# Float32 embeddings ahead of the loop, constants' products on TensorE, two transposes of X on TensorE and the last graph in halves, in a two-layer graph kernel

## The chip, the cores and the metric

The kernel runs on one core of a Trainium2 chip. The metric is device time in microseconds. Three runs of the kernel before took 383.33, 384.19 and 385.52 us, median 384.19. One further execution was profiled: 383.39 us, of which the span from the first to the last instruction is 381.6 us.

## The reference, cut to what matters

There are 32 graphs of 256 nodes with 256 features. Each goes through two attention layers, and nothing passes from graph to graph.

```
def L0(x, A, w, a):                       # layer 0
    y = x @ w;  s = y @ a
    E = s[:, None] + s[None, :];  E = tanh(E / 8) * 8;  E = where(E >= 0, E, 0.1 * E)
    E = exp(E) * A;  E = E / E.sum(-1) * A.sum(-1)
    return E @ x @ w
def L1(X, A, Wv, bv, aw, ab, Wk, bk):      # layer 1
    Xw = X @ Wv + bv;  sj = Xw @ aw[:256];  si = Xw @ aw[256:]
    P = A * exp(leaky_relu(sj[None, :] + si[:, None] + ab, 0.2));  P = P / (P.sum(-1) + 1e-12)
    H = 0
    for k in range(3): H = H + X @ Wk[k] + bk[k];  X = P @ X
    return relu(H)
x = layernorm(x + L0(x, adj, w, a))
x = layernorm(x + L1(x, adj, Wv, bv, aw, ab, Wk, bk))
```

## The kernel before, in words

A graph's matrices lie on 128 partitions in two row groups (t) and two feature groups (c). Every engine has its own program: an ahead-of-loop list of steps (`straight`), a loop of three rounds of eight turns (`steady`, 24 turns), and a closing list. A step is named with a graph's number, counted from the end of the batch in the closing list (-1 is the last graph); each engine works its list strictly in order and waits on semaphores that count graphs. There is no planner in the code: the orders are written out. In the loop a turn works on several graphs at once: TensorE does `weights1`, `hop1`, `weights0`, `embed`, `hop2`, `weights2`, `attend0`, each for another graph. Graphs 0 to 5 get through `attend0` ahead of the loop, graphs 6 and 7 are embedded there.

The path of a graph is: `embed` (x @ w with a column for s) -> `s0_column` (DVE) -> s as a row on all partitions -> `tanh` (ACT) -> `leaky0` (DVE) -> `exp_0` (ACT) -> `times_adj0` (POOL) -> `attend0` (PE) -> `residual0`, `stats0`, `moments0` (DVE) -> `std0` (POOL) -> `norm0`, `high` (ACT) -> `low` (DVE) -> transposed X -> `weights2`, `weights1`, `weights0` (PE, float16 in a high and a low part, three products) -> `s1_columns` (DVE) -> row of s1 -> `z`, `leaky1`, `exp_1`, `times_adj1` -> `hop1` -> `add_V1` -> `hop2` -> `residual1`, `relu_add`, `stats1`, `moments1` (DVE) -> `std1` (POOL) -> `finish`, `store` (ACT).

- `embed` (L319 to L331) takes x transposed in two reduced parts, `xT_high` made by ACT (L539) and `xT_low` by POOL (L642), and w in two, `w_high` (L534) and `w_low` (DVE, L682): three products for each c and t.
- The row of s comes in two ways. For graphs 0 to 3 in layer 0 and for 0, 1 and the last four in layer 1 DVE makes diagonals (L864) and TensorE spreads them with a matrix of ones (L396, L405). For all others SP sends the columns to DRAM (`pair_row`) and reads the row back on all partitions (`pair_all`, `spread_pair`). `send_pair(g)` (L291) carries both the s0 of graph g and the s1 of graph g - 4, so that it waits for both; graph 4 has `send_s0`.
- X16 is transposed by a DMA that SP issues (`turn`, L278), for every graph.
- Constants: v = Wv @ aw is made by DVE products with a row sum (L688, L690) out of `wv`, `aw_all`, `bv_all`, which ACT's queue loads after w has landed (L460 to L464). `largest_entries`, `top_of_all`, `scales` find powers of two for the float16 parts, with `turn_top` and `spread_top` on TensorE.
- `stay_warm(20)` (L431) is 20 idle products of TensorE, while nothing has landed.
- The last graph's rows go through L831, L840, L777, L785, POOL's L621 to L629, ACT's L555 and one store (L561), both row groups in every step.

The core of `embed` and of the transposing DMA:

```
for xp, wp in ((xT_high, w_high), (xT_high, w_low), (xT_low, w_high)):
    last = nc.tensor.matmul(bank[:, t, 0:D + 2], xp[:, g.half, c, t:N:T], wp[:, c, :],
...
sp.dma_start_transpose(XT[:, g.slot].rearrange("p k t c n -> p (k t c) n"),
                       X16[:, g.slot].rearrange("p k t d -> p (k t d)"))
```

## Time and profile before

| | value |
|---|---|
| median of three runs | 384.19 us |
| profiled execution | 383.39 us, span 381.6 us |
| PE busy | 359.4 us, 94% of the span |
| DVE, ACT, POOL busy | 316.9, 274.0, 224.7 us |
| mean granted clock of TensorE | 0.979 |
| DMA | 60.24 MB, mean 158 GB/s |

PE is TensorE's products and PEld its weight loads, which overlap them; DVE is VectorE, ACT ScalarE, POOL GpSimd, SP the engine that issues most transfers. A name with a q at its end (ACTq) is the engine's sequencer, issuing a transfer. A float32 product stands in the trace as two records. The difference of 1.8 us between the profiled time and the span lies outside the instructions. The granted clock has two levels in this trace's rows, 1.2 and 2.4 GHz; a value between them is a stretch that holds both.

### The profile page before, as it was taken

Reading aid. Unit: us, or ns where it says so; the run is one execution under the profiler, and the core shown is the slowest. Engines: PE = TensorE matmul, PEld = TensorE weight load, DVE = VectorE, ACT = ScalarE, POOL = GpSimd, SP = SyncE. Lnnn points to the kernel's source line nnn. Section 1 sums busy time; section 2 is a strip of 40 time slices with the busy share of each in tenths; the row PEclk is TensorE's granted clock in tenths of the full one; section 3 lists DMA queues with packets and bytes.
Section 4 is the critical chain, followed back from the end, with each engine's and each line's share of the span. In section 5 each row is a group of like instructions: output and inputs, shape, how many; then the busy total and the mean of one; then the engine's idle time right before and its main releaser. Section 6 shows DMA issues by size and latency. Waiting matters only on the chain.

```text
span 381.6 us, 8099 instructions
## 1 busy us (share of the span) xinstructions
PE 359.4 (94%) x2387; PEld 317.8 (83%) x2387; DVE 316.9 (83%) x921; ACT 274.0 (72%) x614; POOL 224.7 (59%) x366
## 2 busy tenths in 40 slices
PE   8585898999999999999999999999999999999991
PEld 7574687888888888888888888888888888888981
DVE  0499667889989888889898988889888988988784
ACT  0587675877787887878868787778868778566433
POOL 1448262667765766666666566666657574473542
PEclk9899699999999999999999999999999999999997
DMA  6952719865556667666656655566664634431012
GB/s 240 394 207 46 203 27 217 224 188 142 159 166 199 180 177 188 184 160 170 189 148 143 194 179 188 174 188 180 166 178 107 182 74 134 122 74 29 19 66 110
DMA packets 70550, 60.24 MB, mean 158 GB/s; under 512 B 44672, under 2 KB 46208, under 8 KB 70528
## 3 DMA queue, kind: packets, MB, share of 16 engines
q1 hardware_dynamic: 64144, 49.62, 49.1%
q10 hardware_dynamic: 6384, 10.36, 7.3%
q8 instruction: 10, 0.16, 0.2%
q14 instruction: 12, 0.10, 0.1%
HBM read 43.12 MB, written 8.45 MB: 135 GB/s over the span
## 4 chain that ended last, share of the span: by engine, by line
PE 85%; DMA 4%; ACT 3%; DVE 2%; POOL 2%; issue 2%; ACTq 1%; POOLq 0%; SPq 0%
PE p L351 21%; PE pX L378 14%; PE pU L388 14%; PE pY L341 14%; PE pX L351 10%; PE pY L328 10%; DMA w_a<-in_w 1%; DMA pair_all<-pair_row 1%; DMA pair_row<-scores 1%; POOL xT_low L642 1%; POOL E L648 1%; PE pS L405 1%; ACT res L555 1%; ACTq L468 0%; DVE X L763 0%
## 5 line engine op out<-in xcount | busy, mean ns | idle before, releaser
L351 PE MATMUL p<-Wh,XT 128*128 128x256 f16 x512 | 94.6, 272 | 0.0
L648 POOL TENSOR_TENSOR E<-E,adj_in 128x512 f32<-128x512 f32 x32 | 40.8, 1276 | 53.8 <-ACT E L498 53.8
L351 PE MATMUL p<-Wl,XT 128*128 128x256 f16 x256 | 69.6, 272 | 0.0
L341 PE MATMUL pY<-y,E 128*128 128x257 f32 x248 | 61.4, 391 | 5.0 <-POOL E L648 3.8
L378 PE MATMUL pX<-G,E 128*128 128x257 f32 x256 | 61.1, 381 | 0.0
L388 PE MATMUL pU<-U,E 128*128 128x256 f32 x256 | 60.5, 379 | 0.0
L652 POOL TENSOR_TENSOR E<-E,adj_in 128x512 f32<-128x512 f32 x32 | 45.4, 1418 | 24.9 <-ACT E L525 24.9
L642 POOL TENSOR_TENSOR xT_low<-xT_in,xT_high 128x512 fp32r<-128x512 f32 x32 | 49.5, 1548 | 16.8 <-ACT xT_high L539 16.8
L555 ACT ACTIVATE res<-H,shift,rstd 128x256 f32<-128x256 f32 x64 | 34.8, 592 | 33.3 <-POOL shift L629 33.1
L341 PEld LDWEIGHTS pY<-y,E 128*128 128x128 f32 x248 | 47.1, 200 | 10.6 <-POOL E L648 4.3
L351 PEld LDWEIGHTS p<-Wh,XT 128*128 128x128 f16 x512 | 49.7, 97 | 7.2
L378 PEld LDWEIGHTS pX<-G,E 128*128 128x128 f32 x256 | 47.9, 196 | 4.9 <-POOL E L652 0.4
L388 PEld LDWEIGHTS pU<-U,E 128*128 128x128 f32 x256 | 48.1, 196 | 4.0
L492 ACT ACTIVATE X<-X,shift,rstd 128x256 f32<-128x256 f32 x64 | 34.9, 594 | 22.3 <-POOL shift L629 22.2
L351 PE MATMUL pX<-Wh,XT 128*128 128x258 f16 x256 | 47.5, 273 | 0.3 <-DMA XT<-X 0.3
L815 DVE SCALAR_TENSOR_TENSOR X<-X 128x512 f16<-128x512 f32 x32 | 37.7, 1177 | 12.1 <-ACT X L529 12.1
L625 POOL TENSOR_TENSOR rstd<-var,minus_half 128x2 f32<-128x2 f32 x64 | 44.3, 692 | 0.0
L328 PE MATMUL pY<-w_high,xT_high 128*128 128x258 f32 x120 | 37.5, 312 | 7.0 <-DVE w_low L682 5.0
L621 POOL TENSOR_TENSOR var<-mv,eps 128x2 f32<-128x2 f32 x64 | 15.3, 239 | 47.4 <-DVE mv L785 47.1
L328 PE MATMUL pY<-w_high,xT_low 128*128 128x258 f32 x120 | 35.0, 292 | 0.0
L351 PE MATMUL pX<-Wl,XT 128*128 128x258 f16 x128 | 34.9, 272 | 0.0
L328 PE MATMUL pY<-w_low,xT_high 128*128 128x258 f32 x120 | 34.5, 287 | 0.0
(107 smaller groups left out, 762.4 us busy)
## 6 DMA issues: line engine op xcount, KB each, us to landing
xT_in<-in_xT SPq DMA_DIRECT2D x32, 256.0 KB, 5.5
adj_rows<-in_adj SPq DMA_DIRECT2D x32, 256.0 KB, 6.1
adj_in<-in_adjT SPq DMA_DIRECT2D x32, 256.0 KB, 6.0
x_in<-in_x SPq DMA_DIRECT2D x32, 256.0 KB, 5.8
result<-res ACTq DMA_DIRECT2D x32, 256.0 KB, 2.7
pair_all<-pair_row SPq DMA_DIRECT2D x28, 256.0 KB, 5.1
W<-in_Wk ACTq DMA_DIRECT2D x1, 768.0 KB, 13.2
XT<-X SPq DMA_TRANSPOSE x32, 3.1
```

What stands on the lines that cost most here:

```text
L328: last = nc.tensor.matmul(bank[:, t, 0:D + 2], xp[:, g.half, c, t:N:T], wp[:, c, :], start=(n == 0), stop=(n == 3 * C - 1))
L341: last = nc.tensor.matmul(bank[:, t, 0:D + 1], E0[:, g.slot, j, t:N:T], y[:, g.slot, j, :], start=(j == 0), stop=(j == T - 1))
L351: last = nc.tensor.matmul(bank[:, t, 0:hi - lo], XT[:, g.slot, xp, t, c, :], wp[:, c, lo:hi], start=(n == 0), stop=(n == 3 * C - 1))
L378: last = nc.tensor.matmul(pX[:, t, 0:D + 1], E1[:, g.slot, j, t:N:T], G[:, g.slot, j, :], start=(j == 0), stop=(j == T - 1))
L388: last = nc.tensor.matmul(pU[:, t, :], E1[:, g.slot, j, t:N:T], U[:, g.slot, j, :], start=(j == 0), stop=(j == T - 1))
L492: last = nc.scalar.activation(X1[:, g.place, t, :], X1[:, g.place, t, :], ACT.Identity, bias=shift0[:, g.slot, t:t + 1], scale=rstd0[:, g. ...
L555: last = nc.scalar.activation(res[:, g.slot, t, :], H[:, g.slot, t, :], ACT.Identity, bias=shift1[:, g.slot, t:t + 1], scale=rstd1[:, g.sl ...
L625: nc.gpsimd.tensor_tensor(rstd[:, g.slot], var[:, g.slot], minus_half[:, :], ALU.pow)\
L642: nc.gpsimd.tensor_tensor(xT_low[:, g.half], xT_in[:, g.slot], xT_high[:, g.half].bitcast(F32), ALU.subtract).then_inc(xT_low_ready, 1)
L648: nc.gpsimd.tensor_tensor(E0[:, g.slot], E0[:, g.slot], adj_in[:, g.place], ALU.mult).then_inc(E0_ready, 1)
L652: nc.gpsimd.tensor_tensor(E1[:, g.slot], E1[:, g.slot], adj_in[:, g.place], ALU.mult).then_inc(E1_ready, 1)
L815: nc.vector.scalar_tensor_tensor(out=X16[:, g.slot, 1], in0=X1[:, g.place], scalar=X_SCALE, in1=X16[:, g.slot, 0], op0=ALU.mult, op1=ALU.s ...
```

## The change

- `embed` of graphs 0 to 7 uses one full float32 product for each c and t, straight from the loaded `xT_in` and `w_a` (257 columns). Their `high_xT` and `low_xT` steps are gone; `w_high` and `w_low` are made later, `w_low` by POOL, and are needed from the loop on. The loads of xT wait for `embedded` instead of `xT_low`.
- v and the bias sum come from six small float32 products of TensorE (`weigh_v`) into PSUM, out of Wv transposed and aw, bv as columns (prepared on the host by layout only); DVE makes one small product and a copy (`keep_v`). The loads are issued when POOL's constants are ready, not when w has landed.
- X of graphs 0 and 1 is transposed by TensorE, eight 128 x 128 float16 blocks each (`turn_first`), and copied to SBUF by ACT (`keep_XT`). `turn` begins at graph 2.
- The diagonals are made by ACT instead of DVE. `stay_warm` has 17 products.
- The last graph's `hop2` signals each row group, and DVE, POOL, ACT and SP's store take the two row groups one after the other.
- The lists ahead of the loop and behind it are reordered on every engine. The loop's own lists are unchanged.

```diff
-            done(eng, xT_low_ready, g, -SLOTS)
+            done(eng, embedded, g, -SLOTS)
...
+                    sp.wait_ge(half_res, t + 1)
+                    sp.dma_start(rows[:, t, :], res[:, g.slot, t, :]).then_inc(last_stored, 16)
...
-                      (next_rows, 4), (next_xT, 6), (next_xT, 7), (next_rows, 5), (send_s0, 4), (next_x, 4),
-                      (turn, 0), (next_x, 5), (next_rows, 6), (next_adj, 4), (turn, 1)))
+                      (next_rows, 4), (next_rows, 5), (next_x, 4), (next_xT, 6), (next_adj, 4), (next_rows, 6),
+                      (next_xT, 7), (send_s0, 4), (next_x, 5)))
...
+                if isinstance(g.number, int):
+                    landed(pe, xT_landed, g)
+                else:
+                    done(pe, xT_low_ready, g, -FIRST)
                 freed(pe, g, bank_sem, ahead)
                 bank = embed_bank(g)
+                if isinstance(g.number, int):
+                    for t in range(T):
+                        for c in range(C):
+                            last = nc.tensor.matmul(bank[:, t, 0:D + 1], xT_in[:, g.slot, c, t:N:T],
+                                                    w_a[:, c, 0:D + 1], start=(c == 0), stop=(c == C - 1))
+                    last.then_inc(embedded, 1)
+                    return
...
+                for k in range(2):
+                    for t in range(T):
+                        for c in range(C):
+                            last = nc.tensor.transpose(turn_bank[:, (k * T + t) * C + c, :],
+                                                       X16[:, g.slot, k, t, c * P:(c + 1) * P], identity16[:, :])
+                last.then_inc(turned_first, 1)
...
+                if isinstance(g.number, int) and g.number < TURNED:
+                    done(pe, XT_kept, g)
+                else:
+                    landed(pe, turned, g, 1 if g.slot < TURNED else 0)
...
+                        last = nc.tensor.matmul(half_banks[t], E1[:, g.slot, j, t:N:T], U[:, g.slot, j, :],
+                                                start=(j == 0), stop=(j == T - 1))
+                    last.then_inc(half_hopped, 1)
...
+                for c in range(C):
+                    for o in range(C):
+                        nc.tensor.matmul(v_bank[:, c, :], wvT[:, o, c * P:(c + 1) * P], aw_column[:, o, :],
+                                         start=(o == 0), stop=(o == C - 1))
+                for o in range(C):
+                    last = nc.tensor.matmul(v_bank[:, C, :], ones[:, :], bv_aw[:, o, :],
+                                            start=(o == 0), stop=(o == C - 1))
+                last.then_inc(v_weighed, 1)
...
+            stay_warm(17)
+            pe.wait_ge(identity16_ready, 1)
+            pe.wait_ge(wa_ready, 1)
             straight(((embed, 0, None), (embed, 1, None), (spread_s0, 0, None), (embed, 2, y_kept, -2),
-                      (embed, 3, y_kept, -2), (spread_s0, 1, None), (attend0, 0), (spread_s0, 2, None),
-                      (turn_top, 0, tanh0, 0), (spread_s0, 3, None), (attend0, 1), (embed, 4, h_ready, -4),
-                      (spread_top, 0, top_scaled, 0), (attend0, 2), (embed, 5), (attend0, 3), (need_W10, None),
-                      (weights1, 0, tanh0, 2), (need_W2, None), (weights2, 0, h_ready, 1), (embed, 6),
-                      (weights0, 0, tanh0, 1), (spread_s1, 0, up_ready, 0), (weights2, 1, G_kept, -1), (weights1, 1),
-                      (weights2, 2, G_kept, -1), (attend0, 4), (hop1, 0), (spread_s1, 1, z1, -1), (embed, 7),
-                      (hop2, 0, tanh0, 3), (weights2, 3), (weights1, 2), (attend0, 5)))
+                      (spread_s0, 1, None), (weigh_v, 0, None), (embed, 3, y_kept, -2), (attend0, 0),
+                      (turn_top, 0, tanh0, 0), (spread_s0, 2, None), (attend0, 1), (spread_top, 0, top_scaled, 0),
+                      (embed, 4, h_ready, -4), (spread_s0, 3, v_kept, -3), (attend0, 2), (embed, 5),
+                      (turn_first, 0, tanh0, 2), (attend0, 3), (need_W10, None), (weights0, 0, tanh0, 1),
+                      (turn_first, 1, XT_kept, -1), (need_W2, None), (weights2, 0, h_ready, 1), (embed, 6),
+                      (weights1, 0, XT_kept, 1), (weights2, 1, G_kept, -1), (spread_s1, 0, up_ready, 0),
+                      (weights1, 1), (attend0, 4), (weights2, 2, G_kept, -1), (weights1, 2), (spread_s1, 1, z1, -1),
+                      (hop1, 0), (embed, 7), (hop2, 0, tanh0, 3), (weights2, 3), (attend0, 5), (need_w_parts, None)))
             steady(pe, ((weights1, 5), (hop1, 7), (weights0, 7), (embed, 0), (hop2, 7), (weights2, 4), (attend0, 2)))
...
-            act.wait_ge(ld_w, 16)
-            act.dma_start(wv[:, :, :], Wv.rearrange("(c p) o -> p c o", p=P)).then_inc(ld_const, 16)
-            act.dma_start(aw_all[:, :, :], aw.rearrange("(s d) o -> o s d", s=2).to_broadcast([P, 2, D]))\
-                .then_inc(ld_const, 16)
-            act.dma_start(bv_all[:, :], bv[None, :].to_broadcast([P, D])).then_inc(ld_const, 16)
+            act.wait_ge(id_step, 8)
+            act.dma_start(wvT[:, :, :], WvT.rearrange("(c p) d -> p c d", p=P)).then_inc(ld_const, 16)
+            act.dma_start(aw_column[:, :, :], aw_columns).then_inc(ld_const, 16)
+            act.dma_start(bv_column[:, :], bv_columns).then_inc(ld_const, 16)
...
+                nc.scalar.activation(XT[:, g.slot].rearrange("p k t c n -> p (k t c) n"), turn_bank, ACT.Copy)\
+                    .then_inc(XT_kept, 1)
+
+            def make_diagonal(target, column, ready):
+                act.wait_ge(id_step, 8)
+                for t in range(T):
+                    last = nc.scalar.activation(target[:, t, :], identity32[:, :], ACT.Copy, scale=column[:, t:t + 1])
+                last.then_inc(ready, 1)
...
+            straight(((sum_adj, 0), (diagonal_s0, 0), (keep_y, 0), (diagonal_s0, 1), (tanh_first, 0), (keep_y, 1),
+                      (keep_y, 2), (tanh_first, 1), (exp_0, 0), (sum_adj, 1), (high_w, None), (exp_0, 1),
+                      (diagonal_s0, 2), (keep_y, 3), (tanh_first, 2), (sum_adj, 2), (diagonal_s0, 3), (exp_0, 2),
+                      (sum_adj, 3), (keep_y, 4), (tanh_first, 3), (high_W10, None), (high_W2, None), (norm0, 0),
+                      (high, 0), (exp_0, 3), (norm0, 1), (keep_y, 5), (keep_XT, 0), (high, 1), (norm0, 2), (high, 2),
+                      (keep_XT, 1), (sum_adj, 4), (tanh, 4), (keep_G, 0), (diagonal_s1, 0), (exp_0, 4), (keep_V1, 0),
+                      (norm0, 3), (keep_y, 6), (z_spread, 0), (high, 3), (keep_G, 1), (keep_V1, 1), (exp_1, 0),
+                      (diagonal_s1, 1), (keep_G, 2), (z_spread, 1), (sum_adj, 5), (tanh, 5), (exp_0, 5), (norm0, 4),
+                      (keep_y, 7), (high, 4), (exp_1, 1)))
...
-            straight(((low_xT, 0), (low_xT, 1), (low_xT, 2), (low_xT, 3), (times_adj0, 0), (times_adj0, 1),
-                      (low_xT, 4), (std0, 0), (times_adj0, 2), (low_xT, 5), (std0, 1), (times_adj0, 3), (std0, 2),
-                      (low_xT, 6), (std0, 3), (sum_bias, None), (times_adj0, 4), (times_adj1, 0), (low_xT, 7)))
+            straight(((times_adj0, 0), (times_adj0, 1), (times_adj0, 2), (std0, 0), (sum_bias, None), (std0, 1),
+                      (times_adj0, 3), (std0, 2), (std0, 3), (low_w, None), (times_adj0, 4), (times_adj1, 0)))
...
+            def half_rows(g, t):
+
+                dve.wait_ge(half_hopped, t + 1)
+                done(dve, V0_kept, g)
+                done(dve, res_ready, g, -SLOTS)
+                nc.vector.scalar_tensor_tensor(out=H[:, g.slot, t, :], in0=half_banks[t], scalar=r1[:, g.slot, t:t + 1],
+                                               in1=V0[:, g.slot, t, :], op0=ALU.mult, op1=ALU.add).then_inc(half_H, 1)
...
+            straight(((bias_products, None), (s0_column, 0), (s0_column, 1), (s0_column, 2), (leaky0, 0), (leaky0, 1),
+                      (keep_v, None), (largest_entries, None), (s0_column, 3), (residual0, 0), (top_of_all, None),
+                      (leaky0, 2), (stats0, 0), (residual0, 1), (s0_column, 4), (moments0, 0), (scales, None),
+                      (stats0, 1), (leaky0, 3), (moments0, 1), (residual0, 2), (low_W10, None), (low, 0),
+                      (s0_column, 5), (stats0, 2), (moments0, 2), (low_W2, None), (low, 1), (residual0, 3), (low, 2),
+                      (stats0, 3), (s1_columns, 0), (moments0, 3), (leaky0, 4), (s0_column, 6), (need_b_sum, None),
+                      (keep_V0, 0), (s1_columns, 1), (leaky1, 0), (low, 3), (s1_columns, 2), (residual0, 4),
+                      (stats0, 4), (moments0, 4), (add_V1, 0), (leaky0, 5), (leaky1, 1), (s0_column, 7),
+                      (residual1, 0), (relu_add, 0), (low, 4), (s1_columns, 3), (stats1, 0), (residual0, 5),
+                      (moments1, 0)))
```

## Rows read from the trace of the kernel before

**Rows 1.** Stages of the span: window, length, each engine's busy time (instructions), clock, DMA.

```profile
0.00:13.85 13.85, 7.65 (x41) 7.49 (x41) 2.19 (x6) 3.75 (x8) 2.96 (x14) 1.00 0.80 288
13.85:24.37 10.52, 9.07 (x57) 8.47 (x57) 7.74 (x23) 5.74 (x15) 4.96 (x4) 0.84 1.01 379
24.37:40.46 16.09, 10.91 (x60) 9.33 (x60) 14.13 (x49) 13.12 (x31) 10.98 (x17) 0.93 0.33 67
40.46:51.84 11.38, 11.38 (x74) 9.62 (x75) 6.55 (x22) 7.86 (x18) 4.24 (x7) 0.80 0.45 118
51.84:67.76 15.92, 14.69 (x96) 12.33 (x95) 12.75 (x33) 10.38 (x24) 7.34 (x9) 1.00 0.74 170
67.76:322.85 255.09, 255.09 (x1731) 226.00 (x1730) 227.12 (x647) 202.60 (x461) 168.01 (x265) 1.00 0.62 169
322.85:373.52 50.67, 50.66 (x336) 44.55 (x334) 43.86 (x135) 28.39 (x58) 23.48 (x44) 1.00 0.24 62
373.52:381.60 8.08, 0.00 (x0) 0.00 (x0) 2.62 (x11) 2.18 (x4) 2.69 (x8) 0.65 0.28 108
```

**Rows 2.** Chain that ended last, ahead of the loop: start, length, what.

```profile
0.74 5.06 DMA w_a<-in_w
...
9.92 1.28 ACT L539
...
13.85 2.65 PE pY L328 x12
...
40.46 3.77 PE pY L341 x8
...
50.06 0.45 PE pS L405 x4
...
52.26 4.25 DMA pair_row<-scores
...
56.53 4.66 DMA pair_all<-pair_row
...
61.21 0.91 ACT E L484 x2
...
63.91 0.53 ACT E L498
...
65.91 2.01 PE pY L341 x8
```

**Rows 3.** The same chain inside the loop: a `weights2`, an `attend0`, an `embed`.

```profile
75.49 1.32 PE pX L351 x12
76.81 1.75 PE pY L341 x8
...
82.92 1.46 PE pY L328 x12
```

**Rows 4.** Groups of the whole span: count, busy us, mean ns, idle before, releaser.

```profile
L434 PE MATMUL pU<-ones 128*128 128x128 f32 x40 | 7.6, 381 | 1.2 <-POOL G L607 1.2
L688 DVE CUSTOM_DVE_ANT_0 res<-wv,aw_all 128x256 f32<-128x256 f32 x4 | 3.6, 946 | 0.0
L648 POOL TENSOR_TENSOR E<-E,adj_in 128x512 f32<-128x512 f32 x32 | 40.8, 1276 | 53.8 <-ACT E L498 53.8
```

**Rows 5.** Groups of the whole span that bear on the transposes.

```profile
L413 PE MATMUL pS<-identity,top 128*4 128x128 f32 x1 | 0.3, 273 | 0.0
L351 PEld LDWEIGHTS p<-Wh,XT 128*128 128x128 f16 x512 | 49.7, 97 | 7.2
```

**Rows 6.** Timeline of the last graph's tail: start, length, engine, line.

```profile
373.55 0.88 DVE L831 SCALAR_TENSOR_TENSOR H<-pU,r,V 128x256 f32<-128x256 f32 x2
...
376.09 0.15 DVE L785 BATCH_NORM_AGGREGATE mv<-bn 128x2 f32<-128x6 f32 x1
...
377.95 1.09 ACT L555 ACTIVATE res<-H,shift,rstd 128x256 f32<-128x256 f32 x2 [0.47 <-POOL shift L629]
379.07 0.34 ACTq L561 DMA_DIRECT2D result<-res  x1
```

More of the change, by code:

```diff
@@ L22 @@
 FIRST = 8
+TURNED = 2
 EPS = 1e-5
@@ L390, in hop2, with hop2_halves @@
                 last.then_inc(hopped2, 1)
+            def hop2_halves(g, bank_sem=H_ready, ahead=-1):
+                done(pe, U_ready, g)
+                freed(pe, g, bank_sem, ahead)
+                for t in range(T):
+                    for j in range(T):
+                        last = nc.tensor.matmul(half_banks[t], E1[:, g.slot, j, t:N:T], U[:, g.slot, j, :],
+                                                start=(j == 0), stop=(j == T - 1))
+                    last.then_inc(half_hopped, 1)
             def spread_s0(g, bank_sem, ahead=0):
@@ L448, in _ @@
-            steady(pe, ((weights1, 5), (hop1, 7), (weights0, 7), (embed, 0), (hop2, 7), (weights2, 4), (attend0, 2)))
-            straight(((weights1, -5), (weights0, -7), (hop1, -7), (weights0, -6), (attend0, -2, h_ready, -1),
-                      (weights2, -4), (weights0, -5), (hop2, -7), (hop1, -6), (weights1, -4),
-                      (attend0, -1, h_ready, -1), (hop2, -6), (weights2, -3), (spread_s1, -4, z1, -27),
-                      (weights0, -4), (hop1, -5), (weights1, -3), (spread_s1, -3, z1, -1), (weights2, -2), (hop2, -5),
-                      (hop1, -4), (weights1, -2), (spread_s1, -2, z1, -1), (weights0, -3), (weights2, -1), (hop2, -4),
-                      (hop1, -3), (spread_s1, -1, z1, -1), (weights0, -2), (hop1, -2, U_ready, -1), (hop2, -3),
-                      (weights1, -1), (hop1, -1, U_ready, -1), (hop2, -2), (weights0, -1), (hop2, -1)), B)
+                      (spread_s0, 1, None), (weigh_v, 0, None), (embed, 3, y_kept, -2), (attend0, 0),
@@ new lines, in _ @@
+                      (weights1, 1), (attend0, 4), (weights2, 2, G_kept, -1), (weights1, 2), (spread_s1, 1, z1, -1),
+                      (hop1, 0), (embed, 7), (hop2, 0, tanh0, 3), (weights2, 3), (attend0, 5), (need_w_parts, None)))
+            steady(pe, ((weights1, 5), (hop1, 7), (weights0, 7), (embed, 0), (hop2, 7), (weights2, 4), (attend0, 2)))
+            straight(((weights0, -7), (hop1, -7), (weights0, -6), (weights1, -5), (weights2, -4),
+                      (attend0, -2, h_ready, -1), (weights0, -5), (hop2, -7), (hop1, -6), (weights0, -4),
+                      (weights1, -4), (attend0, -1, h_ready, -1), (spread_s1, -4, z1, -27), (weights2, -3),
+                      (hop2, -6), (hop1, -5), (weights0, -3), (spread_s1, -3, z1, -1), (weights1, -3), (weights2, -2),
+                      (hop2, -5), (hop1, -4), (spread_s1, -2, z1, -1), (weights0, -2), (weights2, -1), (hop2, -4),
+                      (hop1, -3), (weights1, -2), (spread_s1, -1, z1, -1), (hop1, -2, U_ready, -1), (hop2, -3),
+                      (weights1, -1), (hop1, -1, U_ready, -1), (hop2, -2), (weights0, -1), (hop2_halves, -1)), B)
@@ L841, in relu_add, with last_rows @@
                                                op0=ALU.max, op1=ALU.add).then_inc(relu_added, 1)
+            def half_rows(g, t):
[4 more added lines that the diff above has]
+                                               in1=V0[:, g.slot, t, :], op0=ALU.mult, op1=ALU.add).then_inc(half_H, 1)
+                dve.wait_ge(half_H, t + 1)
+                done(dve, X1_ready, g)
+                nc.vector.scalar_tensor_tensor(out=H[:, g.slot, t, :], in0=H[:, g.slot, t, :], scalar=0.0,
+                                               in1=X1[:, g.place, t, :], op0=ALU.max, op1=ALU.add)\
+                    .then_inc(half_added, 1)
+                dve.wait_ge(half_added, t + 1)
+                nc.vector.bn_stats(bn1[:, g.slot, t, :], H[:, g.slot, t, :]).then_inc(half_bn, 1)
+                dve.wait_ge(half_bn, t + 1)
+                nc.vector.memset(waiter1[:, g.slot], 0.0)
+                nc.vector.bn_aggr(mv1[:, g.slot, t, :], bn1[:, g.slot, t, :]).then_inc(half_mv, 1)
+            def last_rows(g):
+                for t in range(T):
+                    half_rows(g, t)
             def stats1(g):
@@ L859, in s1_columns @@
                                                op0=ALU.mult, op1=ALU.add).then_inc(s1_ready, 1)
-            def make_diagonal(target, column, ready):
-                dve.wait_ge(id_step, 8)
-                for t in range(T):
-                    last = nc.vector.tensor_scalar(target[:, t, :], identity32[:, :], column[:, t:t + 1], None,
-                                                   ALU.mult)
-                last.then_inc(ready, 1)
-            def diagonal_s0(g):
-                done(dve, s0_ready, g)
-                make_diagonal(diagonal0[:, g.number], scores[:, g.slot, 2], diagonal0_ready)
```

207 lines of the change are left out of this document (116 added, 91 removed).

## The prediction

> **What bounds the kernel now.** I read the busy time stage by stage first [rows 1]. It shows three parts. Behind 67.76 us TensorE has no idle time: 255.09 us busy of 255.09 in the loop and 50.66 of 50.67 in the closing list, at clock 1.00. In these 306 us a step of another engine can't be saved; only TensorE's work or a new wait would move them, and the change leaves that work as it is. Ahead of the loop TensorE is busy for 7.65 + 9.07 + 10.91 + 11.38 + 14.69 = 53.70 us of 67.76, part of it useless (the warm-up products, 7.65) and part at the low clock (0.84, 0.93 and 0.80 in three stages). The last 8.08 us are the last graph's tail, without TensorE. So the change can win ahead of the loop, and a little in the tail.
>
> Then I followed the chain of waits ahead of the loop [rows 2]. w lands at 5.80. ScalarE does its first function at 9.92, since it issues constants' transfers until then, and a table load of 1.28 stands ahead of the reduced parts; TensorE embeds graph 0 at 13.85 only. Graph by graph the chain comes back through ScalarE, GpSimd and VectorE until `attend0`(3), which starts at 40.46 and takes 3.77 us; the same step takes 1.75 in the loop [rows 3], so the clock was at its lower level, 1.2 GHz, behind a stage in which TensorE worked 10.91 of 16.09 us [rows 1]. From 40.46 to 51.84 TensorE is busy throughout. At 51.84 `weights2`(1) is done, and what follows is a path of transfers: `send_pair`(5) 4.25 us from 52.26, `spread_pair`(5) 4.66 from 56.53, `tanh`(5) at 61.21, `exp_0` at 63.91, `attend0`(5) at 65.91.
>
> **The change, part by part.** All of it against the profiled execution of 383.39 us. I walk the new lists in order and give each milestone.
>
> *Start, 13.85 to 7.8.* `embed`(0) needs w_a with its column, xT of graph 0 and the end of the warm-up. w lands at 5.80 [rows 2]; the two small sums behind it lie within VectorE's 2.19 us of that stage [rows 1], so about 6.7. The warm-up starts after 1.2 us of idle time and its 40 records take 7.65 [rows 1, 4]; 34 records take 6.5, to 7.75. The embedding no longer waits for ScalarE, whose first function was at 9.92, nor for the two low parts. xT(0)'s landing is hidden before; it is issued right behind w, and at 288 GB/s mean in that stage [rows 1] its 0.26 MB cost 0.9 us behind w, so 6.7. Constants' loads (0.26 + 0.77 + 0.38 MB) now share the DMA with it from 2 us on; half the rate would make it 7.6. I take 7.8: 6.05 us gained (between 4 and 6.1).
>
> *Graphs 0 to 3, 10.52 to 9.1.* A full float32 embedding has four products of 257 columns, the form of `attend0`: 1.75 us against 1.46 for the reduced one [rows 3], 0.29 more, eight times 2.3 us in all. In this stage: embed(0), embed(1) 3.5, a spread 0.45, embed(2) 1.75, a spread 0.45 [rows 2, 3], to 13.95; then `tanh`(1) 0.91, which stands ahead of `exp_0`(0) in ScalarE's list, exp 0.53 [rows 2], GpSimd 1.28 [rows 4], handoffs 0.2: attend0(0) at 16.9 where it was 24.37. ScalarE's diagonals are new: two functions of 128 columns cannot cost more than tanh's two of 256, 0.91, and not less than nothing; they run beside the embeddings. The constants' products, 4 of 946 ns on VectorE in the trace, stood ahead of `leaky0`(0); their six float32 products on TensorE come between two embeddings, below one spread (0.45) each way. 1.4 us gained (0 to 2.5).
>
> *attend0(0) to attend0(3), 16.09 stays.* VectorE is busy for 14.13 of 16.09 us there [rows 1]. By the new lists its order is residual0(0), top_of_all, leaky0(2), stats0(0), residual0(1), moments0(0), scales, stats0(1), leaky0(3), residual0(2), and `embed`(5) waits for residual0(2). Hardly anything of VectorE's work of this stage is removed (the diagonals of graphs 2 and 3, at most 0.9), and ScalarE takes two diagonals for two reductions. So TensorE keeps a gap of some 3 us ahead of embed(5), and I price the stage at no gain (-1.5 to +2). attend0(3) at 33.0.
>
> *attend0(3) to the end of weights2(1), 11.38 to 9.6.* New list: attend0 1.75, weights0, weights2, weights1, weights2 each 1.32, embed 1.75, and `turn_first`(1) [rows 3]. Eight transposes of float16: the trace has one transpose of 273 ns, whose record overlaps its neighbours, and float16 weight loads of 97 ns [rows 5]; loads and products are pipelined, so between 8 x 0.097 = 0.8 and 8 x 0.273 = 2.2 us. I take 0.8. `turn_first`(0) lies in the gap ahead of attend0(3). Sum 9.6, if the clock is high. The transposing DMA and its landing go off this path (weights1(0) had its input by then anyway). What is late next: keep_XT(1), one ScalarE function of 1024 columns, about 1.1 us from tanh's 0.91 for 512, beside embed(6). 1.8 us gained (-1.5 to +2).
>
> The trace has the transpose at 273 ns with other products beside it [rows 5]. The Trainium skill, VectorE: DVE Perf Modes, section The three transpose paths, gives 390 ns for a 128 x 128 transpose on TensorE in bfloat16; estimated from that page, 16 of them in a row would be 6.2 us, where the sum above has 1.6, and the gain would be 4.6 us less (rival 2).
>
> *weights2(1) to the end of attend0(5), 15.92 to 14.9.* The path by transfers stays: 0.4, 4.25, 4.66 and tanh 0.91 [rows 2]. Behind tanh(5) ScalarE did three other steps until 63.91, 1.79 us; now exp_0(5) stands directly behind it and waits for leaky0(5) alone, bounded by 0.88 for two halves of the same width on VectorE [rows 6]. That is 0.9 to 1.0 less: 13.1 instead of 14.07. TensorE's own work in that time, two spreads, four `weights`, attend0(4), hop1(0), embed(7), hop2(0), is 0.9 + 5.3 + 7.0 = 13.2, the same. With attend0(5) 1.75: 14.9. 1.0 gained (0 to 1.5); neither a faster path nor a faster engine alone brings more.
>
> *Loop and closing list: 0.* The loop's lists are the same. In the closing list TensorE does the same work in another order, all covered before; `spread_s1`(-1) comes one `weights` (1.3 us) nearer to hop1(-1), and the diagonals move to ScalarE, 28.39 of 50.67 us busy [rows 1]. 0, and at worst 1.5 us of gaps.
>
> *Tail, 8.08 to 7.7.* Before: VectorE from 373.55 to 376.24, ScalarE's two functions to 379.04, the store from 379.07 to 381.6 [rows 6]. Now the first half is ready 0.87 us ahead of hop2's end, but VectorE still has graph -2's statistics and moments, so it starts at about +0.2. Each half's four steps wait for one another: half of 2.7 us of work and four handoffs, some 1.6 each, so the second half is at +3.4 where both were at +2.7. GpSimd +4.8, one ScalarE function +5.4 instead of two at +5.5; the store is half as long and takes 2.2 of the 2.5: 7.7. 0.4 gained (-0.5 to +1.3).
>
> **Sum.** 6.05 + 1.4 + 0 + 1.8 + 1.0 + 0 + 0.4 = 10.65: 383.39 - 10.65 = 372.7. The median of the runs is 0.8 above the profiled execution, so 373.5.
>
> **Rivals.**
>
> 1. *The clock falls again, or the start is bound by loads.* Before it was at 0.93 and 0.80 in two stages behind gaps [rows 1]; the gap ahead of embed(5) stays. Then attend0(3) and what follows run at 1.2 GHz as they did: attend0's 3.77 against 1.75 is 2.0, and about 1.2 more with the steps beside it (0.20 of 11.38 us is 2.3 at least). For it: the same gap in the same place. Against: no long gap precedes the first embedding now, and busy shares rise. In the trace the clock was low behind the stages with idle time. The Trainium skill, TensorE: Matmul & The Clock Gate, section PE-mode transpose, says that transposes do not count as activity for the clock; `turn_first`(0) would then leave the gap as idle as it was. Time: 373.5 + 3 = 376.5. The same holds for loads that come late, at 379 GB/s and a DMA share of 1.01 already [rows 1]: 1.4 MB of constants ahead of the graphs' data cost up to 1.4/0.38 = 3.7 us.
>
> 2. *The transposes don't overlap.* Then each takes the record's 273 ns [rows 5] and a group 2.2 us; `turn_first`(0) lies in the gap, `turn_first`(1) on the path: 1.4 us more, 374.9, which is inside the forecast's own range. For it: products of 128 columns have no long stream to hide a weight load. Against: loads of 97 ns.
>
> 3. *VectorE follows more closely than I walk it.* TensorE's whole work ahead of the loop is 8 x 1.75 (embed) + 8 x 1.32 + 6 x 1.75 + 3.5 + six spreads 2.7 + transposes 1.6 + small ones 0.8 = 43.7 us from 7.8, so that the loop could start at 51.5 instead of 67.76. That is 16.3, with the tail 366.7 + 0.8 = 367.5. Against: the gap ahead of embed(5) and the path by transfers. A part of it gives 368 to 371.
>
> 4. *The front moves, the loop's start doesn't.* If the loads or `send_pair`(5), one in-order queue on SP, held the old times, only the tail and the last stage would gain: 381 to 384. For it only that SP's queue waits for many things; each of them is earlier now.
>
> 5. *Slower, by the loop.* The load of xT(g) waits for embedded(g - 4) instead of xT_low(g - 4). The loop has no idle time at all; a wait of 0.45 us in each of 24 turns would give back 10.8 us, and from there the kernel is slower: 385 at 0.5 us. Against: SP reaches this load only behind `send_pair`(g - 3), which waits for weights2(g - 7), a step of a later turn than embed(g - 4), so more than a turn (10.6 us) of cover.
>
> **Chances.** Forecast (371 to 375.5) 0.38; rival 1 (375.5 to 379) 0.26; rival 2 0.12; rival 3 (below 371) 0.16; rival 4 0.05; rival 5 0.03. Range 368.5 to 379: it leaves out part of rival 3 and rivals 4 and 5, under 0.2. About 0.5% (1.9 us) is what a measurement can tell from no change. Faster by more 0.94, within 0.03, slower 0.03.
>
> **What would show it.** embed(0) starts near 7.8; attend0(0) near 17 and attend0(3) near 33, with a gap of about 3 us ahead of embed(5); PE busy share 1.00 from the loop's first step, which starts near 57.5, to hop2(-1) 306 us later; eight transposes within 1 us; the tail at 7.7. Wrong it is where the clock is below 1 between 25 and 45 us, where a transposes' group takes over 2 us, or where the loop shows idle time on TensorE.

## The result and the profile after

The changed kernel takes 372.85 us in the median of four runs (372.14 to 374.83), beside 383.76 for the kernel before (381.36 to 385.52, four runs). The ratio is 0.9728 with a 95% interval of 0.9662 to 0.9794: about 2.7% faster. Run again on another occasion it took 372.96 (six runs), ratio 0.972 (0.9681 to 0.9759). The forecast was 373.5 in a range of 368.5 to 379.

The profiled execution took 374.83 us with a span of 372.8. Its stages are cut at the steps of [rows 1]: the first embedding, `attend0`(0), `attend0`(3), the end of `weights2`(1) and the loop's first step; the last two cuts lie 0.5 us ahead of the steps that [rows 1] has there, the end of the loop and the end of the last product. The columns are window, length, busy time of PE, PEld, DVE, ACT and POOL, granted clock, DMA share and GB/s.

```profile
0.00:7.32 7.32, 6.08 (x35) 6.08 (x35) 1.06 (x6) 1.28 (x1) 1.03 (x12) 1.00 0.69 177
7.32:17.43 10.11, 9.69 (x55) 8.30 (x53) 2.97 (x8) 7.13 (x22) 1.27 (x1) 1.00 1.01 363
17.43:32.37 14.94, 11.82 (x60) 9.33 (x59) 13.33 (x48) 12.32 (x32) 8.81 (x13) 1.00 0.87 275
32.37:41.85 9.48, 9.48 (x74) 8.36 (x75) 5.90 (x20) 8.55 (x19) 5.40 (x10) 1.00 0.21 44
41.85:59.15 17.30, 15.09 (x97) 12.88 (x97) 9.78 (x27) 11.63 (x27) 4.75 (x8) 1.00 0.68 163
59.15:314.25 255.10, 254.99 (x1728) 225.87 (x1727) 226.40 (x647) 200.77 (x456) 167.31 (x265) 1.00 0.61 171
314.25:364.90 50.65, 50.65 (x338) 44.73 (x337) 41.40 (x127) 32.79 (x72) 22.78 (x44) 1.00 0.22 58
364.90:372.80 7.90, 0.52 (x3) 0.12 (x1) 3.53 (x15) 2.29 (x4) 3.22 (x12) 0.67 0.19 66
```

Against [rows 1] the five stages ahead of the loop change by -6.53, -0.41, -1.15, -1.90 and +1.38 us. From there on, cut at the same steps as before (59.15, 314.76 and 365.43 us), the loop takes 255.61 us where it took 255.09, the closing list 50.67 as before, and the tail 7.37 where it took 8.08: +0.52, 0.00 and -0.71. Together that is -8.8, the difference of the spans. Of it 6.9 us are won before `attend0`(0) starts. The granted clock is 1.00 ahead of the loop where it was 0.84, 0.93 and 0.80 in three stages. The one stage that became clearly longer is the one with the path by transfers.

The chain of waits ahead of the loop (start, length, what) shows it, beside [rows 2]:

```profile
3.27 7.08 DMA ab_all<-in_ab
...
17.69 1.87 DVE top L813 x3
...
26.26 2.01 ACT Wh L665 x4
...
32.37 2.01 PE pY L371 x8
...
35.70 0.45 PE p L393 x8
...
44.05 2.75 SPq L266
...
47.48 5.92 DMA pair_all<-pair_row
...
57.33 1.98 PE pY L371 x8
```

The first line is the smallest load of all, `ab_all` (0.5 KB), which was issued behind three others of its queue and landed at 10.35; VectorE's `bias_products` waited for it, and `s0_column`(0) stood behind. `attend0`(3) at 32.37 takes the short time. The eight transposes of a graph take 0.45 us. Then SP spends 2.75 us on issuing one load between `send_pair`(5) and `spread_pair`(5), and the spread row takes 5.92 us to land where it took 4.66.

The same stretch of the chain in the second profile of this kernel (span 370.9), without the long issue:

```profile
42.63 4.05 DMA pair_row<-scores
...
46.70 4.82 DMA pair_all<-pair_row
...
51.54 0.92 ACT E L555 x2
...
55.45 1.98 PE pY L371 x8
```

### The profile page after: what moved, and what is told of

Its sections match the earlier page's. It is cut to its first block, busy times and chain, and to the rows that moved or that the text cites. A ratio compares the mean times of both kernels' runs of the same rounds, so it can differ in the third digit from the quotient of the medians.

```text
span 372.8 us, 8072 instructions
## 1 busy us (share of the span) xinstructions
PE 358.3 (96%) x2377; PEld 315.7 (85%) x2377; DVE 304.4 (82%) x893; ACT 276.8 (74%) x628; POOL 214.6 (58%) x363
## 4 chain that ended last, share of the span: by engine, by line
PE 86%; DMA 3%; DVE 3%; ACT 3%; SPq 1%; POOL 1%; issue 1%; ACTq 0%; POOLq 0%
PE p L381 21%; PE pX L426 15%; PE pU L436 14%; PE pY L371 13%; PE pX L381 11%; PE pY L358 9%; DMA ab_all<-in_ab 2%; DMA pair_all<-pair_row 2%; PE pY L350 1%; SPq L266 1%; ACT E L555 1%; ACT Wh L665 1%; ACT X L563 1%; PE pX L371 1%; DVE top L813 1%
## 5 line engine op out<-in xcount | busy, mean ns | idle before, releaser
L770 POOL TENSOR_TENSOR E<-E,adj_in 128x512 f32<-128x512 f32 x32 | 41.3, 1290 | 67.2 <-ACT E L569 67.2
L371 PE MATMUL pY<-y,E 128*128 128x257 f32 x248 | 59.6, 382 | 2.4 <-ACT y L633 1.8
L436 PE MATMUL pU<-U,E 128*128 128x256 f32 x248 | 58.6, 379 | 0.0
L645 ACT ACTIVATE res<-H,shift,rstd 128x256 f32<-128x256 f32 x62 | 33.8, 592 | 32.4 <-POOL shift L730 32.4
L774 POOL TENSOR_TENSOR E<-E,adj_in 128x512 f32<-128x512 f32 x32 | 46.0, 1439 | 19.7 <-ACT E L596 19.7
L436 PEld LDWEIGHTS pU<-U,E 128*128 128x128 f32 x248 | 46.5, 196 | 3.8
L722 POOL TENSOR_TENSOR var<-mv,eps 128x2 f32<-128x2 f32 x63 | 14.1, 224 | 57.7 <-DVE mv L898 57.3
L764 POOL TENSOR_TENSOR xT_low<-xT_in,xT_high 128x512 fp32r<-128x512 f32 x24 | 38.7, 1615 | 0.0
L381 PEld LDWEIGHTS p<-Wl,XT 128*128 128x128 f16 x256 | 24.7, 97 | 9.3
L637 ACT ACTIVATE G<-pX,down 128x512 f32<-128x512 f32 x32 | 22.0, 686 | 12.1 <-DVE scores L992 12.1
L358 PE MATMUL pY<-w_high,xT_high 128*128 128x258 f32 x96 | 29.4, 306 | 0.0
```

The lines of the kernel that those rows point to most:

```text
L371: last = nc.tensor.matmul(bank[:, t, 0:D + 1], E0[:, g.slot, j, t:N:T], y[:, g.slot, j, :], start=(j == 0), stop=(j == T - 1))
L381: last = nc.tensor.matmul(bank[:, t, 0:hi - lo], XT[:, g.slot, xp, t, c, :], wp[:, c, lo:hi], start=(n == 0), stop=(n == 3 * C - 1))
L436: last = nc.tensor.matmul(pU[:, t, :], E1[:, g.slot, j, t:N:T], U[:, g.slot, j, :], start=(j == 0), stop=(j == T - 1))
L645: last = nc.scalar.activation(res[:, g.slot, t, :], H[:, g.slot, t, :], ACT.Identity, bias=shift1[:, g.slot, t:t + 1], scale=rstd1[:, g.sl ...
L764: nc.gpsimd.tensor_tensor(xT_low[:, g.half], xT_in[:, g.slot], xT_high[:, g.half].bitcast(F32), ALU.subtract).then_inc(xT_low_ready, 1)
L770: nc.gpsimd.tensor_tensor(E0[:, g.slot], E0[:, g.slot], adj_in[:, g.place], ALU.mult).then_inc(E0_ready, 1)
```

## The experiments

Each ratio is to the kernel before, run beside it on the same chip. The kernels have five to twelve runs each. The changed kernel itself ran in one group, with `tail_whole`, `dma_turns` and `f32_alone`; the other variants of it ran in later groups on another chip, so they are compared with it by these ratios, and a difference of their medians to its 372.96 us is only as good as that.

**The changed kernel again.** No edit.

> The changed kernel itself, once more. In its first trace SP took 2.75 us to issue one load (adj_in, at 44.05 us) between send_pair(5) and spread_pair(5), where the others take 0.33 to 0.45, and tanh(5) waited for it. Theory A: that is an accident of the profiled execution, which took 374.83 us where three others took 372.14 to 373.23; then this trace has no such issue, pair_all is sent about 2 us earlier, the loop starts near 57 and the span is 370 to 371. Rival B: the stall belongs to the kernel (it comes where SP enters its loop); then it is here again, with a span near 372.8.

Measured: 372.96 us (372.64 to 373.42), span of the profile 370.9. No long issue: theory A by this run. But `tail_whole` and `f32_loads` below have an issue of 2.76 and 2.51 us at the same step, and `dma_turns` one of 1.91 at the load of xT; the ten other traces have none above 0.9 us there, though six of the fourteen have one of 1.0 to 1.7 us in a later turn of SP's loop, up to 75 us. The profile has an instruction queue, q8: its one transfer between 38 and 48 us took 1.5% of the 16 engines' time in the changed kernel with the long issue, and 0.6% without; it took 1.5% in `tail_whole` and 1.4% in `f32_loads`. So the long issue comes and goes from one execution to the next, in several kernels, and goes together with a slow instruction transfer; that this one causes it was not tried. From the start of `send_pair`(5) to the landing of the spread row it is 53.40 - 42.29 = 11.1 us with it and 51.52 - 42.63 = 8.9 without. Half of the 2.2 us is the later issue of the row; the other half is its landing, 5.92 us for 4.82. In `tail_whole`, whose issue was as long, the row landed in 4.53 us and the way took 9.7.

**One part alone: float32 embeddings in the kernel before.**

```diff
+                            last = nc.tensor.matmul(bank[:, t, 0:D + 1], xT_in[:, g.slot, c, t:N:T],
+                                                    w_a[:, c, 0:D + 1], start=(c == 0), stop=(c == C - 1))
...
-            straight(((high_xT, 0), (high_w, None), (high_xT, 1), (sum_adj, 0), (high_xT, 2), (keep_y, 0),
+            straight(((sum_adj, 0), (keep_y, 0),
```

> The kernel before with one part of the change alone: full float32 embeddings of graphs 0 to 7 out of the loaded xT and w_a, without their xT_high and xT_low; w_high and w_low made later. Lists otherwise as before. Theory A: the front gives the most: embed(0) at about 9 (the 20 warm-up products) instead of 13.85, and GpSimd and ScalarE lose 10.8 and 5 us of work ahead of the loop, against 2.3 us more of products: 5 to 7 us gained, 377 to 379. Rival B: the front's gain is lost again in the stage between attend0(0) and attend0(3), where VectorE was busy 14.13 of 16.09 us with the old constants' products and diagonals: 1 to 3 us gained, 381 to 383.

Measured: 382.08 us (380.30 to 383.04) beside 383.73, ratio 0.9943 (0.9914 to 0.9973). Rival B's size, but not by its mechanism. `embed`(0) started at 7.69 us, 6.2 us earlier than before; at `attend0`(0) (21.78) 2.6 us of that were left, and at `attend0`(3) (39.98) 0.5. VectorE was not full ahead of `attend0`(0); it waited, as the idle times ahead of its steps show (timeline of VectorE; start, length, step, and in brackets the idle time before and what ended it):

```profile
16.00 0.43 DVE L701 CUSTOM_DVE_ANT_0 res<-wv,aw_all 128x256 f32<-128x256 f32 x1 [5.68 <-DMA ab_all<-in_ab]
21.69 1.87 DVE L716 TENSOR_REDUCE top<-W 128x1 f32<-128x512 f32 x3 [2.14 <-DMA W<-in_Wk]
```

The constants' loads, issued behind the landing of w, held VectorE, and with it the graphs that were embedded earlier. The clock took its part: `embed`(3), behind a gap of 3.42 us on TensorE, took 3.04 us, and `embed`(5), behind one of 1.97, took 3.44, where a full float32 embedding takes 1.75 to 2.0 at the high clock.

**The same, with the constants' loads issued at once.**

```diff
-            act.wait_ge(ld_w, 16)
             act.dma_start(wv[:, :, :], Wv.rearrange("(c p) o -> p c o", p=P)).then_inc(ld_const, 16)
```

> f32_alone (the kernel before with float32 embeddings of graphs 0 to 7), and the constants' loads issued at once instead of behind the landing of w. f32_alone gained 1.7 us by the medians, though embed(0) started 5 us earlier: VectorE waited for the constants until 16.0 and for W until 21.7 us. Theory A: the loads held the front's gain; issued 5 us earlier they land 4 to 6 us earlier, and 3 to 5 us more are gained, 377 to 379. Rival B: the DMA is saturated from 6 us on, so loads that come earlier push xT, adj_in and the rows back by the same bytes; under 1.5 us more, 380.5 or above.

Measured: 376.45 us (375.79 to 379.07), ratio 0.9841 (0.9808 to 0.9875). Theory A. One line less is worth 5.6 us by the medians on top of the embeddings' 1.7 (each against the before of its own group, 383.64 and 383.73: 7.2 in all). The largest-entries step starts at 16.42 instead of 21.69 us, and `attend0`(3) at 34.31 instead of 39.98. Some 2.5 of these 5.7 us are the clock: `embed`(3) took 2.01 and `embed`(5) 1.98 us here. These two edits make up 7.2 of the change's 10.8 us; the changed kernel has them in another form, with fewer bytes in the constants' loads and a short wait ahead of them. The early loads without the float32 embeddings were not run. In the kernel before, VectorE's constants' products stood without a wait [rows 4], so the loads held nothing there yet, and little is to be expected from them alone.

**The transposes by DMA again.**

```diff
-TURNED = 2
+TURNED = 0
...
-                      (next_xT, 7), (send_s0, 4), (next_x, 5)))
+                      (next_xT, 7), (send_s0, 4), (next_x, 5), (turn, 0), (turn, 1)))
```

> The changed kernel with X of graphs 0 and 1 transposed by SP's DMA again (turn 0 and 1 behind next_x(5)), no TensorE transposes and no keep_XT. Theory A: two costs come back: the landing of the transposed parts (3 to 5 us behind low(0) and low(1)), so that weights0(0) and weights2(1) wait, and spread_pair(4) behind both on SP's queue, from 29.7 to 36 us, so tanh(4) at 40 waits about 2 us. It takes back 0.9 us of transposes. Sum 2 to 4 us slower, 374.5 to 376.5. Rival B: both lie beside attend0(3) and embed(6); within 0.7 us of the changed kernel.

Measured: 374.30 us (374.10 to 375.35), ratio 0.9762 (0.9722 to 0.9801), 1.3 us above the changed kernel in the same group; between both. Its chain of waits shows the mechanism of theory A at a lower price: SP's transpose, then the spread row of graph 4 behind it on the same queue, then `keep_G` and `weights2`(1).

```profile
33.74 1.23 SPq L295
...
36.01 3.67 DMA pair_all<-pair_row
...
40.12 0.49 ACT E L555
40.61 0.58 ACT G L637
...
41.33 1.49 PE pX L381 x12
```

**The last graph in whole.**

```diff
-                      (weights1, -1), (hop1, -1, U_ready, -1), (hop2, -2), (weights0, -1), (hop2_halves, -1)), B)
+                      (weights1, -1), (hop1, -1, U_ready, -1), (hop2, -2), (weights0, -1), (hop2, -1)), B)
```

> The changed kernel with the last graph's hop2, statistics and store in whole, as before; all else as changed. Theory: in the traces the tail behind the last product is 8.1 us before and 7.4 after, so the time rises by 0.7 us (0.3 to 1.2), to about 373.5. Rival: the halves' handoffs cost what the overlap wins (VectorE's second half ended 0.5 us later than a whole one would), and the time stays within 0.2 us.

Measured: 373.33 us (373.20 to 373.94), ratio 0.9731 (0.9693 to 0.977), 0.4 us above the changed kernel, with overlapping intervals. In the traces the last product ends at 363.66 of 371.7 here (8.0 us) and at 365.43 of 372.8 in the changed kernel (7.4). The halves are worth 0.7 us in the traces; the runs' 0.4 can't be told from nothing.

**The diagonals on VectorE again.**

```diff
-            straight(((sum_adj, 0), (diagonal_s0, 0), (keep_y, 0), (diagonal_s0, 1), (tanh_first, 0), (keep_y, 1),
+            straight(((sum_adj, 0), (keep_y, 0), (tanh_first, 0), (keep_y, 1),
```

> The changed kernel with all ten diagonals on VectorE again, each right behind its column. Theory: VectorE, busy 13.3 of 14.9 us between attend0(0) and attend0(3), takes 0.9 us more there (graphs 2 and 3), and the handoffs to ScalarE go off the path of graphs 0 and 1; between 0.5 us faster and 1 us slower, 372.5 to 374. Rival: the diagonals on VectorE push the whole chain of columns and leaky products; 1.5 to 2.5 us slower.

Measured: 372.29 us (372.03 to 372.46), ratio 0.9714 (0.9686 to 0.9742). No loss: this part of the change earns nothing that can be measured.

**The constants' products on VectorE again,** with the early loads.

```diff
-            straight(((bias_products, None), (s0_column, 0), (s0_column, 1), (s0_column, 2), (leaky0, 0), (leaky0, 1),
+            straight(((s0_column, 0), (s0_column, 1), (products_sj, None), (s0_column, 2), (leaky0, 0), (products_si, None), (leaky0, 1),
```

> The changed kernel with v and the bias made by VectorE's six products with a row sum again (and the wide loads of Wv, aw, bv, 0.38 MB more), issued early as in the changed kernel; no weigh_v, no keep_v. Theory A: VectorE has 6 x 0.42 = 2.5 us more to do ahead of largest_entries, where it was idle for about 6 us before 16 us, less keep_v's 1.4; with the loads' 0.38 MB at 389 GB/s (1.0 us) in front of everything else: 0.5 to 1.5 us slower, 373.2 to 374.2. Rival B: nothing, since the products fall into VectorE's idle time: within 0.3 us.

Measured: 373.38 us (372.11 to 373.62), ratio 0.973 (0.9693 to 0.9767). The median would be theory A, but the interval holds the changed kernel's own ratio. This kernel also has its constants' step behind the first two columns, as the next one has it, and against that one (372.18) it is 1.2 us slower, with overlapping intervals too. So TensorE's `weigh_v` is worth between nothing and 1.2 us, less than the time at which the constants' loads are issued.

**bias_products moved,** the wait for `ab_all` out of the way of the first columns.

```diff
-            straight(((bias_products, None), (s0_column, 0), (s0_column, 1), (s0_column, 2), (leaky0, 0), (leaky0, 1),
+            straight(((s0_column, 0), (s0_column, 1), (bias_products, None), (s0_column, 2), (leaky0, 0), (leaky0, 1),
```

> The changed kernel with one step moved: VectorE's bias_products behind s0_column(0) and s0_column(1). In the changed kernel's trace the first step waits until 10.35 us for the smallest constants' load (ab_all), and s0_column(0) stands behind it, 1.2 us after embed(0) has ended. Theory: spread_s0(0) goes at 10.97, right behind embed(1), instead of 11.39; 0.4 us less in all (0.2 to 0.6), 372.5. Rival: ScalarE's diagonals, keep_y and tanh are the bound there, or the stage behind it waits for VectorE; no change.

Measured: 372.18 us (371.91 to 373.05), ratio 0.9715 (0.9686 to 0.9744), 0.05% from the changed kernel's: no change. The front did become earlier, with 9.33 us from `embed`(0) to `attend0`(0) where the changed kernel's two profiles have 10.11 and 9.54, but `attend0`(3) did not: it starts at 32.67, where they have 32.37 and 32.71. In between, `embed`(4) waits 1.07 us for its load:

```profile
10.30 12.64 DMA xT_in<-in_xT
22.98 2.03 PE pY L350 x8
```

**Two loads earlier in SP's queue,** on top.

```diff
-                      (next_x, 2), (next_rows, 3), (next_adj, 3), (next_x, 3), (next_xT, 4), (next_xT, 5),
+                      (next_x, 2), (next_rows, 3), (next_xT, 4), (next_adj, 3), (next_xT, 5), (next_x, 3),
```

> bias_later with two loads earlier in SP's queue: xT of graph 4 ahead of adj_in of graph 3, xT of graph 5 ahead of x_in of graph 3 (those two are first used near 31 and 34 us). In bias_later's trace xT_in(4) was issued at 10.30 and landed at 22.94, and TensorE waited 1.2 us for it ahead of embed(4), so that its earlier front was lost there. Theory: xT_in(4) lands 1 us or more earlier, embed(4) follows spread_top at once: 0.5 to 1.2 us less than bias_later, 371.0 to 371.7. Rival: from there the path goes by VectorE and ScalarE (tanh(3), Wh, norm0(0)), or by residual0(2) ahead of embed(5); within 0.3 us of bias_later.

Measured: 371.88 us (371.36 to 374.74), ratio 0.9712 (0.967 to 0.9755). Not to be told from the changed kernel. The profiled execution, which took 373.52 us, gained the step that was meant and lost it again in another: embed(5) took 3.46 us, at the lower clock (0.80 in the stage from 30 to 36 us), behind a stage in which TensorE worked 3.49 of 6.00 us. Four of the other five runs took 371.36 to 371.89 us, with a mean clock of 0.993 to 0.995 for the 0.989 of this one.

```profile
21.77 1.96 PE pY L350 x8
...
24.69 2.00 PE pY L371 x8
...
28.66 3.46 PE pY L350 x8
```

```profile
24.00:30.00 6.00, 3.49 (x14) 2.66 (x13) 5.45 (x20) 5.97 (x13) 5.17 (x11) 0.92 0.93 235
30.00:36.00 6.00, 5.68 (x32) 4.45 (x32) 4.86 (x14) 3.29 (x6) 2.63 (x5) 0.80 0.29 55
```

**high_W2 behind exp_0(3),** on top.

```diff
-                      (sum_adj, 3), (keep_y, 4), (tanh_first, 3), (high_W10, None), (high_W2, None), (norm0, 0),
-                      (high, 0), (exp_0, 3), (norm0, 1), (keep_y, 5), (keep_XT, 0), (high, 1), (norm0, 2), (high, 2),
+                      (sum_adj, 3), (keep_y, 4), (tanh_first, 3), (high_W10, None), (norm0, 0),
+                      (high, 0), (exp_0, 3), (high_W2, None), (norm0, 1), (keep_y, 5), (keep_XT, 0), (high, 1), (norm0, 2), (high, 2),
```

> load_order with one more step moved: ScalarE's high_W2 (0.9 us) behind exp_0(3) instead of ahead of norm0(0). In the changed kernel's trace the chain into attend0(3) is tanh(3), the four functions of Wh (2.01 us), norm0(0), high(0), exp_0(3), times_adj0(3). Theory: 0.5 us less than load_order (0.2 to 0.8), since attend0(3) then waits for embed(5) and the transposes instead. Rival: low(0) on VectorE and embed(5)'s wait for residual0(2) hold TensorE as long as before; no change.

Measured: 372.77 us (371.28 to 373.89), ratio 0.9714 (0.9675 to 0.9754). The rival: no change.

**Without the warm-up.**

```diff
-            stay_warm(17)
```

> The changed kernel without the 17 idle products ahead of the first embedding. Theory: TensorE starts cold; in the trace of before, behind 4.96 us of idle time, 24 records of the reduced embedding ran at the lower clock for 3.6 us. The first two embeddings take 3.5 us each instead of 1.75: up to 3.5 us later at spread_s0(0), 2.5 to 3.5 us slower in all, 375 to 376. Rival: the first embeddings' delay is hidden by the loads (the first constants' step waits until 10.35 us, and the DMA is saturated to 24 us); under 1 us slower.

Measured: 375.09 us (373.68 to 376.28), ratio 0.9776 (0.9735 to 0.9816), 2.1 us above the changed kernel's median. The theory in kind, a little below its size: embed(0) takes 3.76 us and embed(1) 2.47, together 2.7 us over the 3.5 of the others.

```profile
6.92 3.76 PE pY L350 x8
10.68 2.47 PE pX L350 x8
```

**The kernel before with its gaps filled.**

```diff
-                      (spread_top, 0, top_scaled, 0), (attend0, 2), (embed, 5), (attend0, 3), (need_W10, None),
+                      (spread_top, 0, top_scaled, 0), (attend0, 2), (warm_gap, None), (embed, 5), (warm_gap2, None), (attend0, 3), (need_W10, None),
```

> The kernel before with eight idle products added on TensorE, five behind attend0(2) and three behind embed(5), where it has gaps of 2.06 and 1.20 us; nothing else is changed, so it tells what the clock alone is worth. In the trace of before the granted clock is at its lower level from 38.0 to 44.9 us. Theory A: with the gaps filled the clock stays at 2.4 GHz and attend0(3) takes 1.75 instead of 3.77 us: 2 to 3 us faster, 381 to 382. Rival B: what the products lay in attend0(3)'s way, or gaps further ahead that still lower the clock, eats it: within 0.5 us of before.

Measured: 381.88 us (381.04 to 383.74) beside 383.64, ratio 0.9958 (0.9939 to 0.9977). In its trace attend0(3) took 1.98 us, as theory A has it, but attend0(2), ahead of the idle products, took 3.71: the clock was low behind the gap of 1.91 us before it. In the kernel before, the same step took 2.01 us behind a gap of 1.92, with the same list up to there: one list kept the clock in one execution and lost it in another. The runs gained 1.8 us and the profiled execution (span 381.9) nothing, so what the clock alone was worth in the kernel before is not settled by this.

## Why the prediction was right, and where it was not

The total was met: 372.85 us for 373.5. Gained us by step, as forecast and in the two profiles of the changed kernel, against the profile of the kernel before:

| | forecast | first profile | second profile |
|---|---|---|---|
| start | 6.05 | 6.53 | 6.28 |
| graphs 0 to 3 | 1.4 | 0.41 | 0.98 |
| attend0(0) to attend0(3) | 0 | 1.15 | 0.49 |
| to the end of weights2(1) | 1.8 | 1.90 | 1.90 |
| to the end of attend0(5) | 1.0 | -1.38 | 0.84 |
| loop and closing list | 0 | -0.52 | -0.51 |
| tail | 0.4 | 0.71 | 0.72 |
| sum | 10.65 | 8.80 | 10.70 |

In the second profile (373.01 us, at the median of the runs) every term is within 0.55 us; that their sum comes out within 0.05 is luck, since misses of both signs cancel. The first profile's execution (374.83 us) took 2.1 us more than the 372.7 forecast for it, and one term, the path by transfers, is off by 2.4.

*Start.* Forecast 7.8 for embed(0), measured 7.32 and 7.57. The warm-up's end set it, as foreseen: without the warm-up (`no_warm`) it started at 6.92, when its inputs were ready.

*Graphs 0 to 3.* Forecast 1.4 us gained, measured 0.41 and 0.98. Two steps of the walk failed. It let VectorE's `bias_products` pass without a wait, and rival 1 spoke of late loads only in bytes. The load that was late has 0.5 KB: it took 7.08 us to land and held `s0_column`(0) until 10.53, which left TensorE a gap of 0.42 us in the first profile and none in the second. And it priced the six products of `weigh_v` below 0.45 us each way, where they took 15.48 - 14.22 = 1.26 us, and left out `embed`(3), which stands between them and `attend0`(0). In the second profile TensorE's own list, without a gap, is the whole 9.54 us of the stage.

*attend0(0) to attend0(3).* Forecast no gain, measured 1.15 and 0.49 gained, within its bounds (-1.5 to +2). embed(5) waited 1.75 us for residual0(2), where I had about 3. The two stages together took 25.05 and 25.14 us for a forecast of 25.2, and hardly depend on how they are divided: from embed(0) to attend0(0) `bias_later` took 9.33 us and `const_dve` 10.42, but to attend0(3) both took 25.4. What `bias_later` won, it lost again at the load for embed(4); from embed(4) to attend0(3) both took 9.7 us, as the changed kernel did.

*To the end of weights2(1).* Forecast 1.8, measured 1.90 (9.48 for 9.6). The clock stayed at 1.00. Eight transposes took 0.45 us where I had 0.8, so rival 2 falls:

```profile
L393 PE MATMUL p<-identity,X 128*128 128x128 f16 x16 | 1.2, 220 | 0.0
L393 PEld LDWEIGHTS p<-identity,X 128*128 128x128 f16 x16 | 1.0, 98 | 0.3 <-DVE X L928 0.2
```

A record is still 220 ns long; what counts is the step from one to the next, 0.45/8 = 56 ns. The Trainium skill's 390 ns (VectorE: DVE Perf Modes, The three transpose paths) does not add up in a row. The Trainium skill, TensorE: Matmul & The Clock Gate, PE-mode transpose, has the same figure as measured in isolation. The clock was at 1.00 through both groups and behind them. By the Trainium skill, the same section, a transpose does not count as busy time in the same way, so they should not have helped to keep it; `dma_turns`, which has none, kept it too (attend0(3) took 2.01 us), and no run here shows more.

*weights2(1) to attend0(5).* Forecast 14.9, measured 17.30 in the first profile and 57.27 - 42.19 = 15.1 in the second. The mechanism was right (the path by transfers, 0.4 + 4.05 + 4.82 + 0.92 in the second) and its price too, as far as the issue is short. The step that failed in the first is the range: I took the transfers' times of one execution as fixed and gave them none upward, and they cost 2.2 us more in the execution with the long issue.

*Loop and closing list.* Forecast 0, measured 0.5 us lost in both profiles, all of it in the loop. The first two turns take 19.89 us up to `attend0` where they took 19.50, with TensorE waiting 0.11 us ahead of the first; the other turns take 10.63 for 10.62. What it waits for is open. Rival 5 has the sign and not the size (0.45 us a turn). Rival 4 falls with the loop's start, 59.15 us for 67.76.

*Tail.* Forecast 7.7, measured 7.4. The second half's statistics ended 3.3 us behind the last product, as worked out (3.4).

*Rival 1's clock* did not come in the two profiles of the changed kernel, and in none of its ten runs is the mean clock below 0.993. It came in `load_order` (0.989), behind a gap of 1.98 us where the two profiles have 1.75, and in `f32_alone` behind one of 1.97; in `f32_loads` it did not, behind one of 1.97. So the gap alone does not decide it, and whether 0.26 was a fair chance is open.

The prediction's largest term, the start, was put down to the embedding alone, as if float32 products and early loads were one thing. `f32_alone` shows that they are not: the embedding started 6.2 us earlier there and 1.7 us came out. The early start only counts with the constants' loads early too.

## What to carry to other kernels

When a step at the front is made earlier, look up what lands just in time for the step behind it: here the float32 embeddings alone gave 1.7 us, and taking away one wait ahead of the constants' loads gave 5.6 more. A tiny load is not quick for being tiny: 0.5 KB took 7.08 us to land among larger loads, and the engine that waited for it early in its in-order list held all steps behind it. But follow a step that is won to the next wait before counting it: taking this one away won 0.2 to 0.8 us at `attend0`(0) and nothing at the end. And a stage with gaps on TensorE can cost twice, once as the gap and once as the low clock behind it, which comes in one execution of a list and stays away in another.

## What the runs showed of the hardware that was not expected

A sum of one column took VectorE 1.05 us instead of 0.15 while GpSimd's product of two SBUF tensors was running, and both ended together (timeline of both engines in the changed kernel; start, length, step):

```profile
16.34 1.05 DVE L821 TENSOR_TENSOR c_bias<-v 128x1 f32<-128x1 f32 x1
```

```profile
16.10 1.27 POOL L770 TENSOR_TENSOR E<-E,adj_in 128x512 f32<-128x512 f32 x1 [14.29 <-ACT E L569]
```

The constants' products of the kernel before had the same: 946 ns in the mean [rows 4], since two of four took 1.49 and 1.46 us beside GpSimd's xT_low and two took 0.42; without xT_low, in `f32_alone`, all four take 0.41 to 0.43. The stall of the changed kernel stands in its chain of waits, between `leaky0`(1) and the largest entries; moving it was not tried. The Trainium skill, SBUF — State Buffer, section SBUF: two separate sides, has the rule: the port pair that VectorE and GpSimd share is locked for the whole instruction, by a VectorE operation with two SBUF inputs too, and the other blocks. The traces agree.
